# The last head's convolution in two image halves, with softmax units and value tiles spread over it

### What is the reference?

```python
x = x + L0_conv_ref(groupnorm(x), ...)
# inside, per head (hd = 32, 3 heads, WIN = 7):
qk = jnp.concatenate([(q * scale).reshape(B * nh, hd, H, W), k.reshape(B * nh, hd, H, W)], axis=1)
attn = conv_general_dilated(qk, w_dm, padding=3) + b_dm + bias_table   # 64 -> 49 channels, 7 x 7 taps
attn = jax.nn.softmax(attn, axis=2)                                    # over the 49 taps
vw = the 49 shifted copies of v
out = jnp.sum(vw * attn[:, :, None], axis=3)
out = w_proj @ out + b_proj
# then, on tokens t:
t = t + linear_attention(layernorm(t))
t = t + ffn(layernorm(t))       # float8-e5m2 operands, float16 sums
```

### What does the change do?

The last head is convolved in two passes: all seven products for the upper 14 row pairs, then all seven for the lower 14. Each matmul of these passes has 209 columns where it had 419, and there are twice as many; the evacuations and mixes of these passes are on half-size slices, twice as many too. Softmax units 4 to 9 now stand at given slots over the two passes (units 8 and 9 need the upper half alone), and value tiles 0 to 3 in the lower pass, in two PSUM banks free at that time; tiles 4 and 5 follow the last product. The unread matmuls between convolution and value sums (`spin` 8, 8, 6, 7 and 7) are gone, and so is the waiting for units 8 and 9 after the convolution. One transform step of the last head (`xf` 2, 1) goes from the last head's first product to product ONE's successor slot in the head before, and the steps after it one place forward. Units 10 and 11 stay where they were, between the first value sums.

```diff
+PASSES = ((0, None), (1, None), (2, 0), (2, 1))
+NPASS = len(PASSES)
+TURNED = (0, 4, 6, 8)
+EV_SHARED = (0, 1, 2, 2)
...
+def pass_of_unit(g):
+    return g // 4 if g < 4 * (NH - 1) else NH - 1 + g // 2 % 2
...
-             (1, 0): [("xf", 1, 1)], (1, 5): [("xf", 2, 0)], (2, 0): [("xf", 2, 1)]}
+             (1, 0): [("xf", 1, 1)], (1, 5): [("xf", 2, 0)], (2, 0): [("xf", 2, 2)]}
...
-            (1, 4): [("raw", 2, 3)], (2, 1): [("xf", 2, 2)], (2, 3): [("xf", 2, 3)],
+            (1, 4): [("raw", 2, 3)], (1, 5): [("xf", 2, 1)], (2, 1): [("xf", 2, 3)],
...
+    begun = {(1, k): k - 1 for k in range(1, 5)}
+    begun |= {(2, 0): 4, (2, 2): 5, (2, 4): 6, (2, 6): 7, (3, 1): 8, (3, 3): 9}
+    spread = {(1, k): k - 2 for k in range(2, 6)}
+    spread |= {(2, 1): 4, (2, 3): 5, (2, 5): 6, (3, 0): 7, (3, 2): 8, (3, 5): 9}
+    copied = {(3, 2): (0,), (3, 3): (1,), (3, 5): (2,), (3, 6): (3,)}
-    for h in range(NH):
+    for p, (h, half) in enumerate(PASSES):
         for k in range(NP):
-            out.append(("conv", h, k, 0))
+            out.append(("conv", p, k, 0))
...
-            if h and 1 <= k < 5:
-                out.append(("soft_exp", 4 * h - 5 + k))
-            if h and 2 <= k < 6:
-                out.append(("probs", 4 * h - 6 + k))
-            out += late.get((h, k), [])
+            if (p, k) in begun:
+                out.append(("soft_exp", begun[p, k]))
+            if (p, k) in spread:
+                out.append(("probs", spread[p, k]))
+            out += late.get((p, k), [])
+            for q in copied.get((p, k), ()):
+                out += [("turn", q), ("windows", q)]
...
-    out += [("turn", 0), ("windows", 0)]
-    out += [("evac", NH - 1, INF)]
-    g = UNITS - 4
-    out += [("turn", 1), ("turn", 2), ("spin", 8), ("soft_max", g), ("soft_max", g + 1), ("spin", 8), ("soft_exp", g),
-            ("soft_exp", g + 1), ("turn", 3), ("spin", 6), ("probs", g), ("windows", 1), ("probs", g + 1),
-            ("windows", 2), ("spin", 7), ("turn", 4), ("windows", 3), ("turn", 5), ("windows", 4), ("spin", 7), ("windows", 5)]
+    out += [("evac", NPASS - 1, INF), ("turn", 4), ("windows", 4), ("turn", 5), ("windows", 5)]
...
+        def rows_of(p):
+            return ROWS2 if PASSES[p][1] is None else ROWS2 // 2
...
-            return conv_ps[gg % 3][0:2 * NO, 0:ROWS2 * TILES - 1]
+            return conv_ps[gg % 3][0:2 * NO, 0:rows_of(gg // NP) * TILES - 1]
...
+        def own(t, p):
+            half = PASSES[p][1]
+            return t if half is None else t.rearrange("p (a m) -> p a m", a=2)[:, :, half * HB:(half + 1) * HB]
...
+        def win_bank(q):
+            return (PS[2], prep_ps)[q % 2] if q < VR else win_ps[q % 3]
...
-            def spin_seam(count):
-                e.wait_ge(prep_ok, 11)
-                spin(count, prep_ps)
...
-                        rhs = src[:, k, y * TILES + part:(y + ROWS2) * TILES + part - 1]
+                        r0 = y + (half or 0) * ROWS2 // 2
+                        rhs = src[:, k, r0 * TILES + part:(r0 + rows_of(p)) * TILES + part - 1]
...
-                e.wait_ge(lg_ok, LAST_LG * (g // 4 + 1))
-                e.wait_ge(ev_free, len(KDVE) * (g // 4 + 1))
+                e.wait_ge(lg_ok, LAST_LG * (pass_of_unit(g) + 1))
+                e.wait_ge(ev_free, len(KDVE) * (pass_of_unit(g) + 1))
...
-                e.wait_ge(vl_ok, q1)
+                e.wait_ge(vl_ok, q1 if zg != 1 else VR)
```

More of the change, by code:

```diff
@@ L128, in order @@
         for k in range(NP):
-            out.append(("conv", h, k, 0))
-            if h or k:
-                out.append(("evac", h - (k == 0), (k - 1) % NP))
-            out += early.get((h, k), [])
-            if h and 1 <= k < 5:
-                out.append(("soft_max", 4 * h - 5 + k))
-            out += mid.get((h, k), [])
+            out.append(("conv", p, k, 0))
+            if p or k:
+                out.append(("evac", p - (k == 0), (k - 1) % NP))
+            out += early.get((p, k), [])
@@ L136, in order @@
+            if (p, k) in begun:
+                out.append(("soft_max", begun[p, k]))
+            out += mid.get((p, k), [])
             if GROUPS[k] == 2:
-                out.append(("conv", h, k, 1))
-            if h == 0 and k + 2 < NP:
+                out.append(("conv", p, k, 1))
+            if p == 0 and k + 2 < NP:
                 out.append(("w", k + 2))
-            ahead = NP * h + k + 2
+            ahead = NP * p + k + 2
             if ahead < NP * NH:
                 out.append(("qk", *divmod(ahead, NP)))
-            if h and 1 <= k < 5:
-                out.append(("soft_exp", 4 * h - 5 + k))
@@ L145, in order @@
-            if h and 2 <= k < 6:
-                out.append(("probs", 4 * h - 6 + k))
-            out += late.get((h, k), [])
-            if h == 1 and k == 0:
+            if (p, k) in begun:
+                out.append(("soft_exp", begun[p, k]))
[4 more added lines that the diff above has]
+                out += [("turn", q), ("windows", q)]
+            if p == 1 and k == 0:
@@ L149, in order @@
                 out += [("image_bias",), ("quantise",)]
-            elif (h, k) in PREP_SLOTS:
+            elif (p, k) in PREP_SLOTS:
                 out.append(("prep", prep))
                 prep += 1
-    out += [("turn", 0), ("windows", 0)]
-    out += [("evac", NH - 1, INF)]
-    g = UNITS - 4
-    out += [("turn", 1), ("turn", 2), ("spin", 8), ("soft_max", g), ("soft_max", g + 1), ("spin", 8), ("soft_exp", g),
-            ("soft_exp", g + 1), ("turn", 3), ("spin", 6), ("probs", g), ("windows", 1), ("probs", g + 1),
-            ("windows", 2), ("spin", 7), ("turn", 4), ("windows", 3), ("turn", 5), ("windows", 4), ("spin", 7), ("windows", 5)]
+    out += [("evac", NPASS - 1, INF), ("turn", 4), ("windows", 4), ("turn", 5), ("windows", 5)]
@@ L345, in build, with product, by_rows @@
         XN_ROWS = ((0, 32), (32, H))
-        def product(h, k):
-            return NP * h + k
+        def product(p, k):
+            return NP * p + k
         def raw_bank(n):
             return raw_ps[n] if n < len(raw_ps) else raw_ps[0]
+        def rows_of(p):
+            return ROWS2 if PASSES[p][1] is None else ROWS2 // 2
         def conv_bank(gg):
-            return conv_ps[gg % 3][0:2 * NO, 0:ROWS2 * TILES - 1]
+            return conv_ps[gg % 3][0:2 * NO, 0:rows_of(gg // NP) * TILES - 1]
         def conv_view(gg):
-            return conv_ps[gg % 3][0:2 * NO, 0:ROWS2 * TILES].rearrange("p (b a n) -> p a b n", a=2, n=TILES)[:, :, :, 0:NB1]
-        def by_rows(t):
-            return t.rearrange("p (a b n) -> p a b n", a=2, n=NB1)
+            return conv_ps[gg % 3][0:2 * NO, 0:rows_of(gg // NP) * TILES]\
+                .rearrange("p (b a n) -> p a b n", a=2, n=TILES)[:, :, :, 0:NB1]
+        def by_rows(t, p):
+            v, half = t.rearrange("p (a b n) -> p a b n", a=2, n=NB1), PASSES[p][1]
+            return v if half is None else v[:, :, half * NB1 // 2:(half + 1) * NB1 // 2, :]
+        def own(t, p):
+            half = PASSES[p][1]
+            return t if half is None else t.rearrange("p (a m) -> p a m", a=2)[:, :, half * HB:(half + 1) * HB]
         def conv_released(e, gg):
@@ L427, in probs_ps @@
             return probs_bank(g, vy)[0:NQ, 0:T * HB].rearrange("p (b x) -> p b x", x=T)
+        def win_bank(q):
+            return (PS[2], prep_ps)[q % 2] if q < VR else win_ps[q % 3]
         def win_v(q):
-            return win_ps[q % 3][0:NQ, 0:4 * CA].rearrange("p (b c) -> p b c", c=CA)
+            return win_bank(q)[0:NQ, 0:4 * CA].rearrange("p (b c) -> p b c", c=CA)
         def strip_wait(e, t):
@@ L552, in strip_part @@
                     assert made[0] == N_WIN
-                    e.wait_ge(conv_ok, NP * NH)
+                    e.wait_ge(conv_ok, NP * NPASS)
                     const(e.memset(tok[:, :, :, C:CA], 1.0))
@@ L680, in largest, with conv @@
                 e.matmul(gn_ps[:, 12:13], ones[0:WPART, :], wmax[:, :], start=True, stop=True).then_inc(wmax_mm, 1)
-            def conv(h, k, part):
-                gg = product(h, k)
+            def conv(p, k, part):
+                gg = product(p, k)
+                h, half = PASSES[p]
                 if part == 0:
@@ L687, in conv @@
                         e.wait_ge(wcl_ok, weight(k, GROUPS[k] - 1) + 1)
-                    e.wait_ge(qk_lo, gg + 1)
+                    e.wait_ge(qk_lo, NP * h + k + 1)
                     if gg >= 3:
@@ L757, in windows @@
                 elif q == 1:
-                    conv_released(e, NP * NH - 3)
-                elif q == 2:
-                    conv_released(e, NP * NH - 2)
+                    e.wait_ge(prep_ok, 11)
+                elif q < VR:
+                    e.wait_ge(vl_ok, q - 1)
+                elif q == VR:
+                    e.wait_ge(vl_ok, VR - 1)
+                elif q < VR + 3:
+                    conv_released(e, NP * NPASS - (1, 3)[q - VR - 1])
                 else:
@@ L765, in windows @@
```

(51 more changed lines are left out.)

### Where does the old version spend its time?

How to read it: one execution, slowest core, us unless ns; L and a number is a source line. 1 busy time by engine, 2 the same in 40 slices (tenths; PEclk the granted TensorE clock), 3 DMA queues, 4 the chain that set the end, 5 groups by cost and what they waited for, 6 DMA issues and landing times.

```text
span 292.8 us, 5487 instructions; the slowest of 8 cores (290.8 to 292.8 us)
## 1 busy us (share of the span) xinstructions
PE 253.8 (87%) x2103; PEld 170.3 (58%) x2103; DVE 209.3 (71%) x469; ACT 132.5 (45%) x256; POOL 70.2 (24%) x102
## 2 busy tenths in 40 slices
PE   1977969899999599998799896989999998899982
PEld 0324546555666255775576475677888855467641
DVE  2686699954989768878688866567777852368762
ACT  0068133654661525232316345466666632058882
POOL 8602000211311111220204011023222242044642
PEclk9995888999999899999799997588999999999999
DMA  6830000000000000000000000000000000000112
GB/s 164 197 59 2 0 1 0 2 0 2 1 0 0 2 1 1 2 0 0 2 0 0 0 2 2 1 3 2 2 2 2 3 2 0 0 1 26 34 45 64
DMA packets 3681, 4.62 MB, mean 16 GB/s; under 512 B 2246, under 2 KB 3303, under 8 KB 3607
## 3 DMA queue, kind: packets, MB, share of 16 engines
q1 hardware_dynamic: 3656, 4.27, 5.9%
HBM read 3.07 MB, written 1.20 MB: 15 GB/s over the span
## 4 chain that ended last, share of the span: by engine, by line
PE 53%; DVE 28%; ACT 7%; issue 6%; POOL 2%; DMA 2%; POOLq 0%; DVEq 0%; ACTq 0%
PE bank L694 11%; PE bank L766 6%; PE bank L795 6%; PE bank L606 6%; PE bank L784 5%; PE bank L841 3%; DVE pl L1167 3%; DVE al L1304 2%; DVE exw L1295 2%; PE bank L846 2%; DMA x<-in_x 2%; DVE rx L1167 2%; PE bank L655 2%; DVE mx L1278 2%; PE bank L673 2%
## 5 line engine op out<-in xcount | busy, mean ns | idle before, releaser
L694 PE MATMUL bank<-qkh,wch 128*98 128x419 f16 x156 | 55.7, 357 | 0.1
L694 PE MATMUL bank<-qkl,wch 128*98 128x419 f16 x156 | 55.4, 355 | 0.0
L694 PE MATMUL bank<-qkh,wcl 128*98 128x419 f16 x156 | 55.1, 353 | 0.0
L573 POOL TENSOR_TENSOR qkl<-pl,qkh 128x465 f16<-128x465 f32 x18 | 19.5, 1085 | 108.4 <-ACT qkh L888 108.4
L1309 DVE TENSOR_TENSOR vl<-bank,vh 100x388 f16<-100x388 f32 x49 | 25.2, 557 | 11.5 <-ACT vh L888 11.3
L606 PE MATMUL bank<-x 96*128 96x512 bf16 x73 | 23.1, 470 | 6.6 <-DMA x<-in_x 6.6
L694 PEld LDWEIGHTS bank<-qkh,wch 128*98 128x98 f16 x156 | 20.2, 130 | 12.1 <-issue 3.1
L985 ACT ACTIVATE ex<-ex,sc 98x392 f32<-98x392 f32 x12 | 7.5, 623 | 40.3 <-DVE ex L1281 40.3
L694 PEld LDWEIGHTS bank<-qkh,wcl 128*98 128x98 f16 x156 | 20.2, 129 | 9.3
L841 PE MATMUL bank<-w1t 96*128 96x384 bf16 x116 | 25.1, 326 | 0.0
L694 PEld LDWEIGHTS bank<-qkl,wch 128*98 128x98 f16 x156 | 20.1, 129 | 7.8
(11 more groups left out here) (200 smaller groups left out, 528.5 us busy)
## 6 DMA issues: line engine op xcount, KB each, us to landing
out<-xo SPq DMA_DIRECT2D x7, 168.0 KB, 2.1
ah<-in_L_conv_w_dm SPq DMA_DIRECT2D x1, 600.2 KB
pl<-in_L_conv_w_dm SPq DMA_DIRECT2D x1, 600.2 KB, 12.7
x<-in_x SPq DMA_DIRECT2D x1, 504.0 KB, 5.7
x<-in_x SPq DMA_DIRECT2D x1, 336.0 KB, 6.3
x<-in_x SPq DMA_DIRECT2D x2, 168.0 KB, 7.0
ws<-in_L_ffn_W SPq DMA_DIRECT2D x2, 144.0 KB
ws<-in_L_conv_w_qkv SPq DMA_DIRECT2D x1, 108.0 KB
```

What stands on the lines that cost most here:

```text
L573: e.tensor_tensor(qkl[:, k, :], pl[:, k, :], qkh[:, k, :], ALU.subtract).then_inc(qk_lo, 1)
L694: last = e.matmul(conv_bank(gg), wt[:, weight(k, part), y * 2 * NO:(y + 1) * 2 * NO], rhs, start=(part == 0 and y == 0 and term == 0), sto ...
```

### What were the times without the change?

| | before |
|---|---|
| time, median of 3 runs | 295.77 us (295.37 to 296.21) |
| the profiled execution's span, slowest of 8 cores | 292.8 us |
| spans of the 8 cores | 290.8 to 292.8 us |
| mean granted TensorE clock, die 0 / die 1 | 0.939 / 0.942 |
| PE / PEld / DVE / ACT / POOL busy | 253.8 / 170.3 / 209.3 / 132.5 / 70.2 us |
| chain of waits, by engine | PE 53%, DVE 28%, ACT 7%, issue 6% |

### Faster or slower?

Change in run time: +2.3%.

The changed kernel takes 302.60 us (301.94 to 302.96) against 295.77 us: a ratio of 1.0229, 95% interval 1.0212 to 1.0245. It is 6.8 us slower. The profiled execution's slowest core, core 6, spans 300.1 us (292.8 before); the median clock of the two dies is 0.922 and 0.934.

A forecast was written before the change was run, and what follows sets the result against it. The prediction took TensorE and VectorE together as the bound: 12 us saved behind the convolution, 7 lost in a longer last head, 1.5 to 2 lost to the transform step, about 3 us less, giving 292.8 us, range 289.0 to 297.0.

The forecast's parts named there:

- both engines at 36 to 37, coupled in order, give a stage of about 40 to 41 us: Last head's convolution: TensorE and VectorE each need 36 to 37 us, together a stage of 40 to 41, 7 us longer.
- The coupling: Last head: in-order hand-over between TensorE and VectorE stretches their 36 to 37 us of work to 40 to 41 us.
- VectorE's work: Last head: units, value tiles and doubled evacuations add some 10 us to VectorE's 29; with one transform step moved, about 37.
- The stage's start: Last head's convolution before the change: said to start at 125.67 and end at 159.36 us, 33.7 us long.
- The unit of 4.35 us: Softmax unit on the chain before the change: 151.88 to 156.23 us, maximum to last subtraction, about 3.6 us of it VectorE.
- The seam: Last product to first value sums: 14 us before, nearly all removed by moving two units and four value tiles, 12 us saved.
- The transform step: Moving one transform step of the last head into the middle head costs that head 1 to 2 us.
- The way to slower that was named: Convolution: weight loads hold half-width matmuls at 120 ns, not 91; 312 add 9 us, ending near 298; slower overall 0.23.
- The clock dip behind the seam: Value sums after the convolution: the last two units still interrupt them, so the clock dip should stay; no size given.
- the expected 3 us: Whole kernel: minus 12, plus 7, plus 1.5 to 2, about 3 us less; chance of faster 0.64.

### Why was the prediction wrong?

**The main cause.** The change is slower because halving the products halved the TensorE work that stands between the first and the second transposes of a softmax unit, while the unit itself did not get shorter. Three groups of twelve matmuls stand between them (two for one unit): 3 times 2.15 us before, 3 times 1.09 us now. From its maximum to the end of its spread a unit takes 3.2 to 4.8 us on VectorE and ScalarE, and VectorE often has an evacuation or a transform step to finish ahead of it. TensorE, which takes its work strictly in order, stood at the second transposes for 9.6 us in all, and VectorE stood 7.6 us for their result (both between 120 and 180 us). With only the second transposes of five units, and the copies and subtractions that belong to them, one product later, the kernel took 295.95 us instead of 302.60 (ratio to the kernel before 0.9999 instead of 1.0229), and the two waits fell to 2.0 and 1.7 us. With units 8 and 9 and the tiles kept out of the stage, the same shift of the other four units brought 308.91 us down to 300.38.

**The step that failed: "both engines at 36 to 37, coupled in order, give a stage of about 40 to 41 us".** The prediction added up each engine's work in the last head and put the coupling at 4 us. The last head took 54.8 us. Two terms were wrong:

- The coupling. TensorE waited 15.0 us inside the stage, against 4.0 us before: 9.6 us at the second transposes, and 5.4 us at the first transposes of the head's first unit. Those stand behind one halved group, 1.1 us, while VectorE still had to end the middle head's logits. The transposes of two more units and four tiles, which had been counted, are only 3.4 us (0.35 and 0.68 us for a unit, 0.34 for a tile). The trace of the kernel before had the numbers to see it: 2.15 us for a group, and 3.9 us from a unit's maximum to the end of its spread.
- VectorE's work. It was put at 37 us and was 42.8 us, since it was counted from too short a stage (next point), and the transform step that was to leave the last head still ran in it, from 121.71 to 124.85 us. With the second transposes later VectorE was busy 41.5 of 48.8 us: without the lockstep too, the head stays longer than 40 to 41 us.

**The stage's start and the unit were read wrongly.** The prediction took the last head to begin at 125.67 us and to last 33.7 us. That row is its second product; product ZERO had run from 121.18 us, and the head lasted 38.0 us. Only 11 of its 13 groups lie in the 33.7 us, so TensorE was less full than was said (busy 34.0 of 38.0 us), and VectorE's work before was 31.2 us and not 29. The unit of 4.35 us, from a maximum to "its last subtraction", ended with the subtraction of the unit ahead of it; its own last one ended at 158.49 us, 6.6 us after its maximum. That hid how long the round trip is that TensorE's work has to cover.

**The seam: right in kind, somewhat too large.** For the stretch from the last product to the first value sums 12 us saved were forecast; 10.7 were (14.0 to 3.3 us). In it the last value tile waited 1.6 us for VectorE.

**The transform step: wrong in sign in the kernel before.** Its earlier place was put at 1 to 2 us of cost in the middle head; in the kernel before, alone, it made 294.38 us of 295.81. Why it helps was not followed further. In the changed kernel it ran ahead of the evacuation for which TensorE stood 5.4 us; its price there was not measured alone.

**The way to slower that was named was not the one.** It was that a halved matmul might cost its weight load, 120 ns, and not half the time. A matmul of half the columns takes half the time: 1.09 us for twelve against 2.15, no sign of the weight load taking over. The Trainium skill, page "TensorE: Matmul & The Clock Gate", section "Back-to-back issue gap", gives columns over 2.4 plus 2.5 ns for an isolated matmul at full clock, worked out 89.6 ns for 209 columns as an estimate; this trace is a stream of weight loads and matmuls, and its starts lie 90 ns apart, which agrees. The price named for that way does not add up either: 9 us more than 292.8 us would be near 302 us and not 298. That the measured time is near 302 us is chance.

**The clock dip behind the seam stayed, as forecast.** In the 20 us from the first value sum on, TensorE's granted clock averaged 0.74 before and 0.67 after, between its levels of 1.2 and 2.4 GHz (0.50 and 1.00), and the time from the first value sum to the end is some 120 us in both.

**Where the expected 3 us went.** Step by step the ratios to the kernel before are: 0.9955 with the transform step alone; 1.0151 with the halves and the longer distance added; 0.9999 with the units and tiles moved and the unread matmuls gone as well; 1.0229 with the short distance that the change has. The move itself is worth 4.5 us and the distance took 6.7 us. That the halves cost about 6 us even with the longer distance has no single shown cause. Without the moved work, VectorE was then busy 32.0 of 36 us in the first part of the head and waited 5.5 us for TensorE's matmuls in the last 8.3 us, so the two engines' loads lay one behind the other. With the moved work, taking the head's first unit as a whole one product later removed most of TensorE's 5.4 us stand and left the time at 295.90 us; VectorE was busy 9.0 of 10 us there, and TensorE's granted clock was 0.70. Which of these holds the halves back stays open.

### What carries over to other kernels?

Before a stage is cut into smaller pieces, look at what its pieces hide: a round trip between engines that was covered by two or three pieces needs more of them when they shrink, so its second part has to move further back in the order. Here four or five half-size groups in place of two or three were enough to end most of the waits. When two engines are each busy for a smaller share of a stretch although work was added, read the waits of both; if each waits for the other, suspect the order first, and move one placement to see. Busy sums give only a lower bound for a stage in which in-order engines hand work to and fro. Find a stage's first instruction by counting them, and follow one unit by its own instructions, before a row of the chain is taken for its start or its end.

### What was not expected of the hardware?

VectorE's spread of the probabilities (a pair of `exw` operations) takes 0.64, 1.25 or 2.12 us, by what GpSimd does at the time. VectorE in the changed kernel (start us, us, engine, line, operation):

```profile
135.09 2.12 DVE L1326 TENSOR_TENSOR exw<-ex,rs 98x196 f32<-98x196 f32 x2
...
165.60 0.64 DVE L1326 TENSOR_TENSOR exw<-ex,rs 98x196 f32<-98x196 f32 x2
```

GpSimd in the same kernel:

```profile
134.78 2.21 POOL L599 TENSOR_TENSOR qkl<-pl,qkh 128x465 f16<-128x465 f32 x2 [11.03 <-ACT qkh L915]
143.07 2.21 POOL L599 TENSOR_TENSOR qkl<-pl,qkh 128x465 f16<-128x465 f32 x2 [6.08 <-ACT qkh L915]
```

The pairs at 135.09 and 143.38 us, under two of GpSimd's subtractions, take 2.12 us each; that at 152.20 us, under one, 1.25; that at 165.60 us, with GpSimd idle, 0.64. The kernel before met one subtraction at each of units 4 to 7 (1.25 us each). So the changed order cost VectorE 0.87 us more in each of units 4 and 5 and 0.61 us less in unit 7, which met none. The Trainium skill, page "SBUF — State Buffer", section "Who interferes with whom", says that a VectorE instruction with two SBUF inputs contends with a GpSimd instruction that reads SBUF; these rows agree with it.
